# Pairs and residues moved to GpSimd, in-place accumulation and strided reduces on VectorE, in a recommendation tower

### What is the reference?

```python
# e: [1024, 39, 16]; filters f0 [39*39, 128], f1 and f2 [128*39, 128]
e = jnp.stack([tbl_0[ids[:, 0]], ..., tbl_38[ids[:, 38]]], axis=1)
x0 = xk = e
for W in [f0, f1, f2]:
    z = jnp.einsum('bfd,bgd->bfgd', x0, xk).reshape(b, f * g, d)
    cur = jnp.einsum('bpd,pm->bmd', z, W)
    outs.append(cur)
    xk = cur
z = jnp.sum(jnp.concatenate(outs, axis=1), axis=-1)      # [1024, 384]
h = jnp.concatenate([z, dense_ctx], axis=1)
h = jnp.maximum(h @ W_top1 + b_top1, 0.0)
h = jnp.maximum(h @ W_top2 + b_top2, 0.0)
y = h @ W_top3
```

### What does the change do?

GpSimd no longer adds ScalarE's blocks. It forms the pairs of each quad but the first and their residues. VectorE takes positions 2, 4, 7 and 9 of a chunk instead of 0, 3, 5 and 8, and accumulates each block in place on a block that ScalarE has written; four tensor_reduces then sum the 24 blocks, 32 of the 128 outputs at a time, with the block index innermost. cur0 is split in one piece of 512 columns and held twice. The pair slots for high parts and residues go from three to two, and the fixed positions of layer 0's work are others. The point at which GpSimd waits for a gathered tile becomes step 16 of 28.

```diff
-DVE_GROUPS = [0, 3, 5, 8]
+DVE_GROUPS = [2, 4, 7, 9]
-DVE_PAIRS = [1, 3, 9, 13, 15, 22, 24]
-ACT_PAIRS_HI = [2, 6, 9, 15, 16, 24, 26]
-DVE_PAIRS_LO = [4, 6, 12, 15, 16, 25, 30]
-PE_W0 = [9, 12, 16, 21, 24, 30, 34]
-ACT_CUR0_LO, ACT_CUR0_HI = 33, 0
-DVE_CUR0_LO, DVE_CROSS0, DVE_CUR0_HI = 34, 37, 3
+SUMS = 4
+SUM_M = M // SUMS
+ACT_PAIRS_HI = [2, 6, 10, 14, 18, 22, 26]
+PE_W0 = [9, 13, 17, 21, 25, 28, 31]
+ACT_CUR0 = 33
+DVE_CUR0, DVE_CROSS0 = 34, 37
-SLOTS = 3
+SLOTS = 2
-GATHERED_AT = 9
+GATHERED_AT = 16
...
+        parts = scaled[:, :, :, :].rearrange("p a g (k m) -> p a (g k) m", m=M)
...
         @block.gpsimd
-            def add_chunk(n, par):
-                for k in range(1, LAST):
-                    pool.wait_ge(s_scaled, n * ACT_F + taken(ACT_GROUPS, ACT_GROUPS[k]))
-                    if k > 1:
-                        pool.wait_ge(s_added, n * ADDS + k - 1)
-                    pool.tensor_tensor(scaled[:, par, 0, :], scaled[:, par, 0, :], scaled[:, par, k, :],
-                                       ALU.add).then_inc(s_added, 1)
+            def make_pairs(q, j):
+                if j == 0:
+                    pool.wait_ge(s_shift0, 16 * BLOCK_SHIFTS * (q + 1))
+                    pool.wait_ge(s_rep, 16 * BLOCK_SHIFTS * (q + 1))
+                if j == FIRST_HALF:
+                    pool.wait_ge(s_shift1, 16 * BLOCK_SHIFTS * (q + 1))
+                pool.wait_ge(s_pairs_lo, BLOCKS * q + max(j - PAIR_SLOTS + 1, 0))
+                pool.tensor_tensor(pairs[:, j % PAIR_SLOTS, :], x_shift[:, j, :], x_rep[:, :],
+                                   ALU.mult).then_inc(s_pairs, 1)
+
+            def make_pairs_lo(q, j):
+                pool.wait_ge(s_pairs_hi, BLOCKS * q + j + 1)
+                pool.tensor_tensor(pairs_lo[:, j % SLOTS, :], pairs[:, j % PAIR_SLOTS, :],
+                                   pairs_hi[:, j % SLOTS, :].bitcast(F32), ALU.subtract).then_inc(s_pairs_lo, 1)
...
+            steps = TILE_QUADS * BLOCKS
+            share = [NF * i // steps for i in range(steps + 1)]
+            early = steps - GATHERED_AT
+            def tile(t, more, last=False):
+                for i in range(TILE_QUADS):
+                    for j in range(BLOCKS):
+                        c = i * BLOCKS + j
+                        if c == GATHERED_AT and not last:
+                            pool.wait_ge(s_gathered, 16 * NF * (t + 2) - 16 * EARLY_F)
+                            pool.wait_ge(s_scratch, 16 * (t + 1))
+                        if c == GATHERED_AT + 1 and more:
+                            start_gathers(t + 2)
+                        if not (last and i == TILE_QUADS - 1):
+                            make_pairs(t * TILE_QUADS + i + 1, j)
+                            if j:
+                                make_pairs_lo(t * TILE_QUADS + i + 1, j - 1)
+                            if j == BLOCKS - 1:
+                                make_pairs_lo(t * TILE_QUADS + i + 1, j)
+                        if last:
+                            continue
+                        if c < GATHERED_AT:
+                            for f in range(share[c + early], share[c + early + 1]):
+                                gather(f)
+                        if c == GATHERED_AT:
+                            permute()
+                        if c > GATHERED_AT and more:
+                            k = c - GATHERED_AT
+                            for f in range(share[k - 1] if k > 1 else 0, share[k] if c < steps - 1 else share[early]):
+                                gather(f)
...
         @block.scalar
             def group(q, par, pos, first):
...
                 if j == ACT_GROUPS[0] and not (first and c < 2):
-                    act.wait_ge(s_fold, FOLDS * (n - 1))
+                    act.wait_ge(s_cur1, SUMS * (n - 1))
...
         @block.vector
-            def group(q, par, pos, first):
+            def group(q, par, pos):
                 c, j = divmod(pos, GROUPS)
-                if j == 0 and not (first and c < 2):
-                    dve.wait_ge(s_fold, FOLDS * (QUAD * q + c - 2) + 1)
+                i = DVE_GROUPS.index(j)
+                dve.wait_ge(s_scaled, q * (QUAD * ACT_F) + c * ACT_F + GF * (i + 1))
                 dve.wait_ge(s_y, POSITIONS * q + pos + 1)
-                for k in range(GF):
+                for k in range(GROUP_F[j]):
                     f = GF * j + k
-                    y = y_ps[:, pos % Y_BANKS, k * M:(k + 1) * M]
-                    a = acc[:, c % 2, (k % 2) * M:(k % 2 + 1) * M]
...
+                    part = scaled[:, c % 2, i, k * M:(k + 1) * M]
+                    dve.scalar_tensor_tensor(out=part, in0=y_ps[:, pos % Y_BANKS, k * M:(k + 1) * M],
+                                             scalar=x_sb[:, par, c, f:f + 1], in1=part, op0=ALU.mult,
+                                             op1=ALU.add).then_inc(s_acc, 1)
+            def sum_chunk(n, par, step, first):
...
+                ms = slice(step * SUM_M, (step + 1) * SUM_M)
+                dve.tensor_reduce(cur1[:, par, ms], parts[:, par, :, ms].rearrange("p k m -> p m k"),
+                                  AX.X, ALU.add).then_inc(s_cur1, 1)
...
             def quad(q, par, first=False, last=False):
                 dve.wait_ge(s_x, 16 * X_LOADS * (q + 1))
                 for pos in range(POSITIONS):
+                    c, j = divmod(pos, GROUPS)
+                    if j in DVE_GROUPS:
+                        group(q, par, pos)
+                        if not (first and c == 0):
+                            sum_chunk(QUAD * q + c - 1, (c - 1) % 2, DVE_GROUPS.index(j), first and c < 3)
```

More of the change, by code:

```diff
@@ L54 @@
 ACT_F = sum(GROUP_F[j] for j in ACT_GROUPS)
-ADDS = len(ACT_GROUPS) - 2
-LAST = len(ACT_GROUPS) - 1
-FOLDS = 5
+PARTS = ACT_F
+SUMS = 4
+SUM_M = M // SUMS
 Y_BANKS = 5
-assert GROUPS % Y_BANKS == 0 and all(GROUP_F[j] == GF for j in range(GROUPS - 1))
-assert ACT_GROUPS[-1] == GROUPS - 1 and GROUP_F[-1] == GF - 1
-DVE_PAIRS = [1, 3, 9, 13, 15, 22, 24]
-ACT_PAIRS_HI = [2, 6, 9, 15, 16, 24, 26]
-DVE_PAIRS_LO = [4, 6, 12, 15, 16, 25, 30]
-PE_W0 = [9, 12, 16, 21, 24, 30, 34]
-ACT_CUR0_LO, ACT_CUR0_HI = 33, 0
-DVE_CUR0_LO, DVE_CROSS0, DVE_CUR0_HI = 34, 37, 3
+assert GROUPS % Y_BANKS == 0 and all(GROUP_F[j] == GF for j in ACT_GROUPS)
+assert all(ACT_GROUPS[i] < DVE_GROUPS[i] for i in range(len(DVE_GROUPS)))
+ACT_PAIRS_HI = [2, 6, 10, 14, 18, 22, 26]
+PE_W0 = [9, 13, 17, 21, 25, 28, 31]
+ACT_CUR0 = 33
+DVE_CUR0, DVE_CROSS0 = 34, 37
 PE_GRAM = 5
 ACT_GRAM = 4
-DVE_FOLD = [2, 3, 5, 6, 8]
 L2_SHARES, L2_SHARES_END = [11, 11, 11, 6], [15, 15, 9]
@@ L78 @@
 X_LOADS = 1 + CHUNK_B
-LO = 3 * P
+FIRST_HALF = 4
 PAIR_SLOTS = 2
-SLOTS = 3
-FIRST_HALF = 4
-GATHERED_AT = 9
+SLOTS = 2
+GATHERED_AT = 16
 EARLY_F = BLOCKS * BLOCK_SHIFTS - 1
@@ L149, in build @@
         pairs_lo = sb("pairs_lo", [P, SLOTS, COLS], F32R)
-        cur0_hi = sb("cur0_hi", [P, COLS], F32R)
-        cur0_lo = sb("cur0_lo", [P, COLS], F32R)
+        cur0_hi = sb("cur0_hi", [P, 2, COLS], F32R)
+        cur0_lo = sb("cur0_lo", [P, 2, COLS], F32R)
         scaled = sb("scaled", [P, 2, len(ACT_GROUPS), GF * M])
-        acc = sb("acc", [P, 2, 2 * M])
-        fold = sb("fold", [P, 2, 2 * M])
         cur1 = sb("cur1", [P, 2, M])
@@ L219, in build @@
         s_w0 = sem("s_w0")
+        s_w1_hi = sem("s_w1_hi")
+        s_w1_lo = sem("s_w1_lo")
         s_w0_hi = sem("s_w0_hi")
         s_w0_lo = sem("s_w0_lo")
-        s_w1_hi = sem("s_w1_hi")
-        s_w1_lo = sem("s_w1_lo")
         s_pairs = sem("s_pairs")
@@ L233, in build @@
         s_scaled = sem("s_scaled")
-        s_added = sem("s_added")
-        s_fold = sem("s_fold")
+        s_cur1 = sem("s_cur1")
         s_gram_ps = sem("s_gram_ps")
@@ L447, in _ @@
             tile(TILES - 2, False)
-            with pool.Fori(0, TILE_CHUNKS // 2) as c2:
-                for par in range(2):
-                    add_chunk((TILES - 1) * TILE_CHUNKS + 2 * c2 + par, par)
+            tile(TILES - 1, False, last=True)
         @block.tensor
@@ L459, in layer0 @@
                 if j == 0 and not first:
-                    pe.wait_ge(s_cur0_lo, 2 * q)
+                    pe.wait_ge(s_cross0, q)
                 hi, lo = pairs_hi[:, j % SLOTS, :], pairs_lo[:, j % SLOTS, :]
@@ L468, in gram_chunk @@
             def gram_chunk(q, c, n, par, first):
-                pe.wait_ge(s_fold, FOLDS * (n + 1))
+                pe.wait_ge(s_cur1, SUMS * (n + 1))
                 pe.wait_ge(s_x, 16 * X_LOADS * (q + 1))
@@ L475, in gram_chunk @@
                 pe.matmul(gram_ps[:, 0:CHUNK_B * FP], cur1[:, c % 2, :],
-                          x_diag[:, bass.ds(par, 1), c, :].rearrange("p a n -> p (a n)"),
+                          x_diag[:, par, c, :],
                           start=True, stop=True).then_inc(s_gram_ps, 1)
@@ L484, in bank_read, with group @@
                     pe.wait_ge(s_scaled, q * (QUAD * ACT_F) + taken(ACT_GROUPS, pos))
-            def group(q, pos, first):
```

(106 more changed lines are left out.)

### Where does the old version spend its time?

One profiled execution on the slowest core, in us unless ns is written; L12 is line 12 of the kernel. 1 busy time (PEld: TensorE's weight loads), 2 busy tenths in 40 slices (PEclk: granted clock), 3 DMA queues, 4 the chain that ended last, 5 costly groups with the idle time before them and its releaser, 6 DMA issues.

```text
span 1543.1 us, 28079 instructions
## 1 busy us (share of the span) xinstructions
PE 1309.8 (85%) x5496; PEld 990.4 (64%) x5496; DVE 1372.0 (89%) x3243; ACT 1021.0 (66%) x3398; POOL 1075.7 (70%) x837
## 2 busy tenths in 40 slices
PE   0078888899888889989898898889898988989989
PEld 0056666677666667667676676667676666667765
DVE  3179999999999999999999989899999999999950
ACT  2047777767766777767676766767676767777761
POOL 7487777976777768976788767877678765454540
PEclk9989999999999999999999999999999999999999
DMA  7341242223221242222312242121422241212010
GB/s 180 70 84 32 55 78 55 57 57 57 53 57 31 56 76 56 57 46 40 71 43 54 54 78 57 38 49 33 76 55 58 56 68 39 54 30 54 3 35 1
DMA packets 155734, 85.00 MB, mean 55 GB/s; under 512 B 112578, under 2 KB 122050, under 8 KB 155572
## 3 DMA queue, kind: packets, MB, share of 16 engines
q1 hardware_dynamic: 134084, 73.27, 23.0%
q10 hardware_dynamic: 11504, 7.71, 1.9%
q0 software_dynamic: 9984, 2.58, 1.6%
HBM read 77.00 MB, written 6.49 MB: 54 GB/s over the span
## 4 chain that ended last, share of the span: by engine, by line
DVE 41%; issue 23%; PE 23%; POOL 6%; DVEq 3%; ACT 2%; DMA 1%; ACTq 0%; SPq 0%; POOLq 0%
DVE acc L798 13%; DVE pairs L763 6%; DVE pairs_lo L769 6%; PE y_ps L498 5%; PE y_ps L500 4%; PE y_ps L499 4%; POOL gathered_x L380 4%; DVE fold L812 4%; DVE cur L822 2%; DVE fold L817 2%; DVE fold L815 2%; DVE acc L794 2%; ACT scaled L633 2%; PE gram_ps L475 2%; DVEq L797 2%
## 5 line engine op out<-in xcount | busy, mean ns | idle before, releaser
L396 POOL TENSOR_TENSOR scaled<-scaled 128x512 f32<-128x512 f32 x512 | 715.2, 1397 | 313.1 <-ACT scaled L633 289.8
L633 ACT ACTIVATE scaled<-y_ps,x_sb 128x128 f32<-128x128 f32 x2944 | 809.8, 397 | 155.4 <-DVE cur L822 148.8
L498 PE MATMUL y_ps<-w_hi,cur_hi 128*128 128x512 f32 (+1 forms) x1280 | 577.2, 451 | 127.4 <-DVE acc L798 115.4
L798 DVE SCALAR_TENSOR_TENSOR acc<-y_ps,x_sb,acc 128x128 f32<-128x128 f32 x1792 | 504.9, 339 | 6.3 <-PE y_ps L500 6.2
L500 PE MATMUL y_ps<-w_hi,cur_lo 128*128 128x512 f32 (+1 forms) x1280 | 505.2, 395 | 0.0
L499 PE MATMUL y_ps<-w_lo,cur_hi 128*128 128x512 f32 (+1 forms) x1280 | 504.2, 394 | 0.0
L380 POOL DMA_INDIRECT gathered_x<-in_tbl,ids_sb x312 | 348.8, 1118 | 101.4 <-issue 72.7
L498 PEld LDWEIGHTS y_ps<-w_hi,cur_hi 128*128 128x128 f32 x1280 | 246.0, 192 | 248.3 <-DVE acc L798 164.2
L615 ACT ACTIVATE pairs_hi<-pairs 128x512 fp32r<-128x512 f32 x224 | 148.1, 661 | 245.3 <-DVE pairs L763 245.3
L500 PEld LDWEIGHTS y_ps<-w_hi,cur_lo 128*128 128x128 f32 x1280 | 245.8, 192 | 53.0
L499 PEld LDWEIGHTS y_ps<-w_lo,cur_hi 128*128 128x128 f32 x1280 | 247.5, 193 | 43.3 <-issue 1.4
(11 more groups left out here) (61 smaller groups left out, 705.1 us busy)
## 6 DMA issues: line engine op xcount, KB each, us to landing
x_shift<-x_by_feature SPq DMA_DIRECT2D x96, 312.0 KB
x_shift<-x_by_feature SPq DMA_DIRECT2D x96, 234.0 KB
x_rep<-x_by_feature SPq DMA_DIRECT2D x96, 78.0 KB
gathered_x<-in_tbl,ids_sb POOLq DMA_INDIRECT x312, 6.0
x_diag<-x_by_column SPq DMA_DIRECT2D x256, 10.0 KB
x_by_column<-permuted_x SPq DMA_DIRECT2D x8, 320.0 KB, 3.0
x_sb<-x_by_column SPq DMA_DIRECT2D x32, 80.0 KB
x_by_feature<-gathered_x SPq DMA_DIRECT2D x7, 312.0 KB, 5.4
```

Of the source, the lines that this page charges most:

```text
L396: pool.tensor_tensor(scaled[:, par, 0, :], scaled[:, par, 0, :], scaled[:, par, k, :], ALU.add).then_inc(s_added, 1)
L498: pe.matmul(y, cur0_hi[:, xs], w1_hi[:, ws], start=True, stop=False)
L633: act.activation(scaled[:, c % 2, ACT_GROUPS.index(j), k * M:(k + 1) * M], y_ps[:, pos % Y_BANKS, k * M:(k + 1) * M], ACT.Copy, scale=x_sb ...
L798: dve.scalar_tensor_tensor(out=a, in0=y, scalar=x, in1=a, op0=ALU.mult, op1=ALU.add).then_inc(s_acc, 1)
```

### What were the times without the change?

| what | before |
|---|---|
| median time of 3 runs | 1548.52 us |
| span of the profiled execution | 1543.1 us |
| the three measured times | 1549.87, 1548.52, 1546.69 us |
| PE busy | 1309.8 us (85%) |
| VectorE (DVE) busy | 1372.0 us (89%) |
| ScalarE (ACT) busy | 1021.0 us (66%) |
| GpSimd (POOL) busy | 1075.7 us (70%) |
| longest waits: POOL for ACT's scaled | 289.8 us |
| ACT's pairs_hi for DVE's pairs | 245.3 us |
| ACT's scaled for DVE's cur1 | 148.8 us |
| PE's y_ps for DVE's acc | 115.4 us |

### What was expected?

TensorE was to bound the kernel at 10.0 us a chunk instead of 11.1: 128 x 1.1 = 141 us less, about 1408 us. Tile waits of 72 us were added back, giving 1480 us, range 1410 to 1620.

### What happened to the run time?

Slower: a run takes 8.3% more time than it did.

The kernel with the change took 1681.03 us (median; 1680.14 to 1681.40 us) against 1549.19 us for the kernel before, run beside it: a ratio of 1.083 with a 95% interval of 1.081 to 1.085. It is slower by 132 us. The forecast was 1480 us, and faster.

What follows compares the result with a forecast made beforehand.

Steps and rivals of the forecast that it cites:

- VectorE would need 8.4 us a chunk: VectorE's load per chunk: 4.3 us for 15 multiply-adds, 3.8 us for four reduces, plus layer 0's sums; below TensorE.
- the price of a reduce of 768 elements: Each new strided reduce on VectorE: about 0.95 us, scaled from 678 ns for 512 elements; 3.8 us a chunk.
- the strongest way to the other side: Reduces stepping 512 bytes may run at half rate, 1.7 us each; VectorE 11.5 us a chunk, about 1640 us; slower 0.23.
- the pace would be the busy time of the busiest engine: Chunk time on all engines: TensorE's 10.0 us a chunk was taken as the pace, against 11.1 us before.
- its rival: VectorE at 11.5 us a chunk and more with new waits on ScalarE's blocks, about 1640 us; slower 0.23.
- GpSimd's wait for the by-feature write: At step 17, before pair 3 of the next quad: 12 us a tile, six times, 72 us given back.
- GpSimd had room for the pairs and residues: GpSimd trades four adds for 3.5 same-size operations a chunk, 1406 ns each, 4.9 us, beside its gathers: it fits.
- TensorE would set the pace at 10.0 us: TensorE's share of a chunk, at most 10.0 us against 11.1 us before: 141 us less over 128 chunks.

### Why was the prediction wrong?

**The cause of the slowdown, first.** The change gave VectorE four reduces a chunk that read elements 512 bytes apart, and each took 1.51 us, where the forecast had 0.95. That ate most of what VectorE was to gain; a ring of waits between VectorE and ScalarE ate more than the rest of it; and a stop of 14.6 us in each of six tiles came on top, for a wait of GpSimd in front of work that the others needed. Each was taken out of the kernel after, which took 1681.0 us. With the reduces reading neighbouring elements alone (a kernel that sums other elements than it should), it took 1488.5 us; with GpSimd's wait for the next tile moved behind the last pair of a quad alone, 1591.1 us; with the four reduces moved behind VectorE's first two positions alone, 1586.2 us; with all three, 1383.8 us. The largest is the strided reduce: four times 0.57 us a chunk. It is also part of what makes the ring long. The three savings sum to 377 us one by one and are 297 us together, so they overlap.

**That VectorE would need 8.4 us a chunk and come under TensorE's 10.0: wrong, and this is the step that failed.** The forecast took the price of a reduce of 768 elements by length from a contiguous one of 512 elements, 678 ns, and got 0.95 us. Read contiguously, the new one measured 0.94 us, so that part of the scaling was right. But it steps 512 bytes between the elements of a sum, and took 1.51 us. Four of them are 6.05 us a chunk in place of 3.8, which makes the forecast's sum 10.6 us in place of 8.4. The forecast had named this as the strongest way to the other side, at 1.7 us a reduce, and had given slower a chance of 0.23 only; no row of the kernel before showed a strided reduce, and the price was left at the cheap end all the same. The time it gave for that case does not follow either: 11.5 us against 11.1 is 51 us more over 128 chunks, and with the 72 us of the stops that is about 1670 us, not 1640, and both lie outside its range, which ended at 1620.

**That the pace would be the busy time of the busiest engine: wrong.** The sum of 10.6 us counts twice where neighbouring operations overlap. VectorE was busy 730.5 of the 900 us from 300 to 1200 us, 10.0 us for each of 73 chunks, less than the 10.6 us of the kernel before. Undisturbed chunks took 11.3 us. The 1.3 us between are what VectorE idles in the ring (1.30 us in the chunk read from the timeline), which the forecast touched only in its rival, as VectorE's new waits on ScalarE's blocks, and gave no time: the last reduce of a chunk frees ScalarE's buffer, ScalarE scales its first group (1.1 us), and only then can VectorE accumulate on it. Putting the reduces two by two behind positions 2 and 4 took ScalarE's wait from 396 to 26 us, VectorE's from 158 to 10 us, and 94.8 us off the time, 0.74 us a chunk.

**That GpSimd's wait for the by-feature write would be given back once a tile: right, and a little short.** The forecast had 12 us six times, 72 us. It measured 14.6 us six times, since the wait ended with the load of the next ids, behind the by-column write, and not with the by-feature write. Moving the wait off the path of the pairs gave 89.9 us, which is about 6 x 14.6 = 88 us: nothing of a stop was made up afterwards.

**That GpSimd had room for the pairs and residues: right.** They took 1.30 and 1.29 us each, and GpSimd was busy 52% of the span. **That TensorE would set the pace at 10.0 us once the rest was out of the way: right in the main.** With all three costs gone a chunk took 9.7 us, TensorE was busy 287 of 300 us, and the kernel took 1383.8 us. But the 10.0 us was not a fixed load. TensorE was busy 9.9 us a chunk in the kernel before and 9.3 us here, in 300 to 1200 us, at a granted clock of 0.97 and 1.00; how much of the difference is the clock was not tested.

With cheap reduces but the stops kept, which is what the forecast had described, the kernel took 1488.5 us, 8.5 us from the 1480 us forecast. Some of that closeness is luck: less the stops a chunk took 9.8 us and not 10.0, which is some 20 us less over 128 chunks, and the stops took 88 us and not 72, 16 us more.

The stride and the other two costs are not independent. Cheap reduces also cut ScalarE's wait for them from 396 to 154 us. Their saving was 192.5 us with the ring and the stops in place, and 121.8 us once those were gone (1505.6 to 1383.8 us). That TensorE, then at 287 of 300 us, became the limit would explain this; it was not shown.

### What carries over to other kernels?

Price a strided reduce by a strided row, or bound it from both sides and let the chances show it: here sums of 24 float32 elements cost 1.6 to 1.8 times as much as soon as neighbours lay 16 bytes or more apart. Before taking the busiest engine's load as the pace, look for a ring through a buffer with two halves: put the last reader of a half early in the next chunk, not at its end. An in-order engine that is given work on the critical path must not keep a wait for a slow transfer in front of that work: the same wait cost 88 us in front of a pair that the next quad needed, and moved behind the last pair of a quad, nothing that shows in the time.

### What did the runs show of the hardware?

A float32 tensor_reduce on VectorE, 128 partitions, 32 sums of 24, took 942 ns on neighbouring elements, 943 ns at steps of 8 bytes, 1531 ns at 16, 1659 ns at 32, 1554 ns at 128 and 1513 ns at 512. All 512 reduces of the kernel after lay between 1419 and 1603 ns. The 332 that overlapped one of GpSimd's pairs or residues had a median of 1530 ns, the 180 others 1496 ns: a reduce with one SBUF operand was not held up by them.

In the kernel before, operations of VectorE with two SBUF operands varied widely beside GpSimd's adds; duration in ns, least, median and most:

```profile
L812 DVE TENSOR_TENSOR fold<-scaled x128: 406/1123/1527, 105.3 to 1492.6; 128x256 f32<-128x256 f32 x128
```

```profile
L817 DVE TENSOR_TENSOR fold<-fold x128: 276/1268/1392, 112.4 to 1493.5; 128x128 f32<-128x128 f32 x128
```

In the kernel after, multiply-adds with one PSUM operand and one in SBUF stayed within 328 to 367 ns beside GpSimd's pairs. The Trainium skill, "SBUF — State Buffer", section "SBUF: two separate sides", says that a VectorE operation with two SBUF inputs and a GpSimd operation take one pair of ports in turns, each for a whole instruction. The trace of the kernel before agrees. Of the 128 folds at line 812, the 29 during which none of GpSimd's adds ran took 406 to 498 ns; the 99 others had a median of 1133 ns. An add has a median of 1.30 us, and the slowest folds took 1.1 us more than the quickest. No run here took the adds away alone.
